# Reordering the first weight and input loads of an eight-core attention kernel

## The chip, the cores and the metric

The kernel runs on all 8 cores of one Trainium2 chip. Each core runs the same program on its own data, and no core waits for another. The metric is the time of one execution in microseconds (us) of device time, taken from the slowest of the eight cores. Of three executions of the kernel before, the median is 105.19 us, the lowest 104.65 us and the highest 105.2 us.

## The reference, cut to what matters

The input `x` is 4 sequences of 512 rows of 128 numbers. It is normalized row by row, then goes through two independent branches whose results are added to `x`:

```python
xn = _layernorm(x, axis=-1)
x = x + _L0_attn_ref(xn, ...) + _L0_ffn_ref(xn, ...)

# main branch: 8 heads of 16, causal attention over all 512 rows, with a rank-one bias
# window branch, two layers:
h = shift_token(x)                 # the upper 64 features come from the row before
q, k, v = jnp.split(h @ wqkv, 3, axis=-1)     # 8 heads of 64: 512 columns each
q = l2norm(q) * qs; k = l2norm(k) * ksc       # then rotary factors
o = local_attention(q, k, v)       # windows of 64 rows and the window before
x = x + o @ wo
h = layernorm(shift_token(x)) @ w1 + b1       # 682 columns, gated by gelu
x = x + (a * gelu(g)) @ w2 + b2
```

All numbers are 32-bit floats. The weights `wqkv` of one layer are 128 rows of 1536 columns: 512 for the queries, 512 for the keys, 512 for the values.

## The kernel before

**Cores and tiles.** Two cores share a sequence; each takes 512 rows of it as four tiles of 128 rows (tile 0 to 3) and delivers 320 rows of the result. The window branch of a core works on tiles 1, 2 and 3, numbered 0, 1 and 2 in the first layer and 3, 4 and 5 in the second.

**What sets the order.** The order is written out by hand: `ORDER` (lines 159 to 183) is one list of steps, and every engine walks the list and does its own part of each step (lines 706, 750, 816, 967 and 1216). Semaphores alone tie the engines together. The list begins, up to the point this text needs, with

```python
stat 0, clear, get 0 0, warm 1 4, xn 0, xT 0, qkv 0 0, get 1 0, xcopy 0, tables 0 0, stat 1, geo, warm 0 12,
get 0 1, xn 1, get 0 2, rot 0 0, xcopy 1, xT 1, rot 0 1, sums 0, add 0 0, add 0 1*, qkv 0 1, tables 0 1,
```

Here `stat g`, `xn g` and `xT g` are the row statistics, the normalization and the transpose of the input tiles of group `g`: group 0 is tile 1 alone (in `xid`, together with an identity matrix), group 1 is tiles 2, 3 and 0 (in `xtok`). `qkv n w` is the product of tile `n` with the query (`w` = 0), key (1) or value (2) weights of its layer. `warm` issues matmuls on a tile of zeros (`spin`) whose result nobody reads: 4 ahead of the first transpose, 12 between `qkv 0 0` and `xT 1`. `geo` prepares the key weights of the main branch on VectorE, and `tables` the rotary tables on GpSimd.

**The loads.** All loads are issued by SyncE in the order of lines 676 to 695, ahead of everything else that engine does, one queue for all. Behind the first input tile (`xid`, line 676) come the query and key weights of the first layer as one load of 1024 columns (line 677, semaphore `s_wf[0]`), the rest of `x` (line 678, `s_x`), small constants, the first rotary table (`rqa`), the main branch's weights (`Wm`), the value weights (line 682, `s_wf[1]`), and then what is needed later.

**Who waits for them.** On TensorE, `qkv 0 0` waits for the query and key weights (line 1260) and for the transposed, shifted first tile `xs` that ScalarE and VectorE copy out (lines 1269 and 1270, copies of lines 828 and 992). `qkv 0 1` and `qkv 0 2` come behind `xT 1`. On VectorE, `stat 1` waits for the rest of `x` (line 971), `geo` behind it for `Wm` and the small constants (lines 1007 and 1008), and `xn 1` behind that for a value that GpSimd computes (line 982) after the first rotary table (line 763). `xT 1` on TensorE waits for `xn 1` (line 1229).

Of the kernel before, what the change touches and what calls it, by code (L numbers as in the profile page):

```python
# [44 lines left out]
INNER = FH * FD  # L45
# [22 lines left out]
def tile_of(n):  # L68

    return n // NTW, TILE0 + n % NTW  # L70
# [193 lines left out]
def build(nc, x_first, x, x_rows, Wqkv, wqkv, small, rope_first, rope, packed_rope, layers, tail, consts, masks, stack_rows, out):  # L264
# [13 lines left out]
    with ExitStack() as ctx:  # L278
        def sb(name, shape, dt=F32):
            return ctx.enter_context(nc.sbuf_tensor(name, shape, dt))  # L280

        def sem(name):
            return ctx.enter_context(nc.semaphore(name))
# [22 lines left out]
        Wf = sb("Wf", [P, DEPTH, 3 * INNER])  # L306
# [77 lines left out]
        s_main = sem("main_in")  # L384
        s_masks = sem("masks_in")
        s_rope = sem("rope_in")
        s_wf = [sem("win_qk_in"), sem("win_v_in")]
        s_small = sem("small_in")
        s_lay = [sem(f"layer_weights_in{l}") for l in range(DEPTH)]
        s_wf1 = sem("win_qkv_in_next")  # L390
# [146 lines left out]
        def rows_of(a, j):  # L537

            first, k, wd, _ = CHUNKS[j]
            return a[first:first + k * wd].rearrange("(t p) d -> p t d", p=wd)  # L540
# [6 lines left out]
        def slots(j):  # L547
            ks = [k for k, _ in slices_of(j)]
            return slice(ks[0], ks[-1] + 1)
# [37 lines left out]
        def add(eng, st):  # L587

            _, n, w = st
            b = n % 2  # L590
            hs = slice(FH * w, FH * w + FH)
            eng.wait_ge(s_rc, 2 * n + w + 1)
            eng.wait_ge(s_rs, 2 * n + w + 1)
            last = ("add", n - 1 - (w and packed(n - 1)), w)
            if n and starred(st) != starred(last):
                eng.wait_ge(s_sum[w], parts(n - 1, w))
            eng.tensor_tensor(qk[:, b, hs, :], qk[:, b, hs, :], rs[:, b, hs, :], ALU.add).then_inc(s_sum[w], 1)  # L597

        def norm(eng, st):

            _, n, w = st
            b = n % 2
            hs = slice(FH * w, FH * w + FH)
            eng.wait_ge(s_rn, n + 1)
            eng.wait_ge(s_sum[w], parts(n, w))
            last = ("norm", n - 1 - (w and packed(n - 1)), w)
            if n and starred(st) != starred(last):
                eng.wait_ge(s_qk[w], parts(n - 1, w))
            eng.tensor_tensor(  # L609
                qk[:, b, hs, :], qk[:, b, hs, :],  # L610
                rn[:, b, hs].rearrange("p (h a) -> p h a", a=1).to_broadcast([P, FH, FD]),
                ALU.mult).then_inc(s_qk[w], 1)
# [61 lines left out]
        @block.sync  # L674
        def _(sp):
            sp.dma_start(xid[:, :, :], x_first).then_inc(s_first, 16)
            sp.dma_start(Wf[:, 0, 0:2 * INNER], wqkv[0, :, 0:2 * INNER]).then_inc(s_wf[0], 16)
            sp.dma_start(xtok[:, :, :], x).then_inc(s_x, 16)
            sp.dma_start(sm[:, :], small).then_inc(s_small, 16)
            sp.dma_start(rqa[:, :], rope_first).then_inc(s_rope, 16)  # L680
            sp.dma_start(Wm[:, :], Wqkv).then_inc(s_main, 16)
            sp.dma_start(Wf[:, 0, 2 * INNER:3 * INNER], wqkv[0, :, 2 * INNER:3 * INNER]).then_inc(s_wf[1], 16)
            sp.dma_start(rqb[:, :], rope).then_inc(s_rope_rest, 16)
            sp.dma_start(cb[:, :, :].bitcast(U16), masks).then_inc(s_masks, 16)
            sp.dma_start(cf[:, :, :], consts).then_inc(s_consts, 16)

            sp.dma_start(stk[KPAD:KM, :, :].bitcast(U16), stack_rows[0:KM - KPAD]).then_inc(s_rows_in, 16)
            sp.dma_start(stq[KPAD:KMAX, :, :].bitcast(U16), stack_rows[KM - KPAD - 1:, :, C0:T]).then_inc(s_rows_in, 16)
            sp.dma_start(lay[:, 0, :], layers[0]).then_inc(s_lay[0], 16)
            sp.dma_start(Wf[:, 1, :], wqkv[1]).then_inc(s_wf1, 16)  # L690
            sp.dma_start(pk[:, :, :], packed_rope).then_inc(s_packed, 16)
            sp.dma_start(lay[:, 1, :], layers[1]).then_inc(s_lay[1], 16)
            sp.dma_start(tl[:, :, :], tail).then_inc(s_tail, 16)
            for j in range(NCK):
                sp.dma_start(xres[0:CHUNKS[j][2], slots(j), :], rows_of(x_rows, j)).then_inc(s_xr, 16)

            def stack(w, p, ready):

                sp.wait_ge(ready, w + 1)
                c0 = FIRST_COL[w]  # L700
                for r_, term in enumerate(TERMS):
                    if term[w] == p:
                        sp.dma_start((stq, stk)[w][MD * r_:MD * (r_ + 1), :, :], part[:, w, p, c0:T])\
                            .then_inc(s_stk, 16)

            for st in steps:
                kind = st[0]

                if kind == "get":
                    _, w, p = st  # L710
                    stack(w, p, (s_p0, s_p1, s_p2)[p])
                elif kind == "mmaxT":

                    sp.wait_ge(s_mmT, 1)
                    sp.dma_start(stq[KMAX:KM, :, :].rearrange("p h (i n) -> p (h i) n", n=P), mmT[0:3 * NTW * MH, :])\
                        .then_inc(s_mst, 16)
                elif kind == "v":

                    n = st[1]
                    l, t = tile_of(n)  # L720
                    i = t - TILE0
                    sp.wait_ge(s_va, n + 1)
                    if i:
                        if l:
                            sp.wait_ge(done["pv"], n - NTW + 1)
                        sp.dma_start(ve[0:WIN, i, :, :], va[0:WIN, i, :, :]).then_inc(s_ve[i], 16)
                    if i + 1 < NTW:
                        if l:
                            sp.wait_ge(done["pv"], n - NTW + 2)
                        sp.dma_start(ve[WIN:P, i + 1, :, :], va[WIN:P, i, :, :]).then_inc(s_ve[i + 1], 16)  # L730
                elif kind == "out":
                    j = st[1]
                    sp.wait_ge(s_yo, j + 1)
                    sp.dma_start(rows_of(out, j), yo[0:CHUNKS[j][2], slots(j), :]).then_inc(s_out, 16)
            sp.wait_ge(s_out, 16 * NCK)
# [475 lines left out]
        def _(pe):  # L1211
# [4 lines left out]
            for st in steps:  # L1216
# [39 lines left out]
                elif kind == "qkv":  # L1256
                    n = st[1]
                    l, t = tile_of(n)
                    if n == 0:
                        pe.wait_ge(s_wf[st[2] // 2], 16)  # L1260
                    if n == NTW:
                        pe.wait_ge(s_wf1, 16)

# [8 lines left out]
                    w = st[2]  # L1272
# [8 lines left out]
                elif kind == "ropeT":  # L1281
                    _, n, w = st
# [8 lines left out]
                elif kind == "score":  # L1291

                    _, n, w = st
# [23 lines left out]
                elif kind == "wT":  # L1317
                    _, n, w = st
# [254 lines left out]
```

## Time and profile before

| | us |
|---|---|
| median of three executions | 105.19 |
| profiled execution, device time | 105.37 |
| its span, slowest core (core 5) | 103.6 |
| its span, fastest core (core 2) | 100.8 |
| TensorE matmul busy on core 5 | 94.9 |
| VectorE, ScalarE, GpSimd busy on core 5 | 76.0, 62.5, 46.5 |

The span runs from the first to the last instruction of a core; the device time of the profiled execution is 1.77 us more than its longest span. The profile is of the slowest core, core 5, unless a row says another. In a row of the timeline the first number is the start in us from the start of the span, the second the time taken; brackets tell how long the engine was idle just before and what ended that. PE is TensorE's matmuls, PEld its weight loads, DVE VectorE, ACT ScalarE, POOL GpSimd, SPq the issuing of a transfer by SyncE. The granted TensorE clock is recorded as 1.000 on all eight cores.

### The profile page before, as it was taken

What the parts mean: (1) busy time and instruction counts of PE and PEld (TensorE: products, weight loads), DVE (VectorE), ACT (ScalarE), POOL (GpSimd) and SP (SyncE); (2) the same over time, 40 slices, a digit from 0 to 9 for tenths busy, and PEclk for the clock granted to TensorE, in tenths of its full rate; (3) what the DMA queues carried; (4) which work ended last, traced back from release to release, by engine and by line L of the source; (5) the groups of instructions that cost most, each with busy time, mean ns of one, the idle gap of its engine ahead of it and who ended that gap; (6) DMA issues with size and microseconds to landing.
All of it is one profiled execution on the core that took longest, in us unless ns stands there. A gap on an engine that the chain in (4) does not pass through costs nothing. (4 is left out here: it accounts for less than half of the span.)

```text
span 103.6 us, 2400 instructions; the slowest of 8 cores (100.8 to 103.6 us)
## 1 busy us (share of the span) xinstructions
PE 94.9 (92%) x775; PEld 68.3 (66%) x775; DVE 76.0 (73%) x198; ACT 62.5 (60%) x187; POOL 46.5 (45%) x58
## 2 busy tenths in 40 slices
PE   6129999999999999899999999999999999999990
PEld 1013354464769688687984686368798789968990
DVE  0326939999996995996999989989978653745621
ACT  3112016586998836664442698989999986329410
POOL 6604282097985600499302044767324883042000
DMA  1899999989974200000000020400000100000002
GB/s 52 103 294 320 277 321 316 302 137 145 126 173 101 51 0 6 0 0 0 6 0 0 9 51 0 101 0 9 0 0 9 36 14 6 0 0 0 0 0 63
DMA packets 5346, 7.85 MB, mean 76 GB/s; under 512 B 834, under 2 KB 4050, under 8 KB 5330
## 3 DMA queue, kind: packets, MB, share of 16 engines
q1 hardware_dynamic: 5335, 7.71, 31.1%
q8 instruction: 6, 0.10, 0.4%
q14 instruction: 5, 0.04, 0.1%
HBM read 5.10 MB, written 0.16 MB: 51 GB/s over the span
## 5 line engine op out<-in xcount | busy, mean ns | idle before, releaser
L1213 PE MATMUL ps<-Wf,xs 128*128 128x512 f32 (+1 forms) x36 | 18.1, 633 | 1.9 <-DMA Wf<-in_wqkv 1.9
L899 ACT ACTIVATE pw<-ps,wmx 128x128 f32<-128x128 f32 (+1 forms) x40 | 13.9, 369 | 3.8 <-DVE wmx L1104 3.7
L609 POOL TENSOR_TENSOR qk<-qk,rn 128x512 f32<-128x512 f32 x10 | 10.7, 1080 | 7.9 <-DVE rn L1064 7.9
L597 POOL TENSOR_TENSOR qk<-qk,rs 128x512 f32<-128x512 f32 x7 | 9.4, 1338 | 8.7 <-DVE rs L1082 4.6
L667 POOL TENSOR_TENSOR pw<-pw,wrec 128x512 f32<-128x512 f32 (+1 forms) x7 | 6.8, 978 | 13.7 <-DVE wrec L1113 13.7
L1213 PE MATMUL ps<-cb 128*128 128x128 bf16 (+3 forms) x58 | 12.3, 242 | 0.0
L1213 PE MATMUL acc<-spin 128*128 128x512 bf16 x32 | 10.8, 487 | 1.0 <-DVE spin L953 1.0
L884 ACT ACTIVATE sq<-ps 128x512 f32<-128x512 f32 x11 | 6.5, 596 | 8.5 <-PE ps L1213 5.4
L1168 DVE TENSOR_REDUCE mmx<-ps 128x1 f32<-128x512 f32 (+2 forms) x18 | 10.6, 624 | 1.0 <-PE ps L1213 0.9
L1213 PEld LDWEIGHTS ps<-kT,bdq 128*128 128x128 f32 x80 | 10.2, 191 | 1.3 <-issue 1.0
L1213 PE MATMUL ps<-kT,bdq 128*128 128x128 f32 (+1 forms) x80 | 10.6, 275 | 0.0
L1213 PEld LDWEIGHTS ps<-Wf,xs 128*128 128x128 f32 (+1 forms) x36 | 5.8, 190 | 4.7 <-DMA Wf<-in_wqkv 2.2
L936 ACT ACTIVATE pm<-ps 128x320 f32<-128x320 f32 (+2 forms) x18 | 8.4, 510 | 0.6 <-PE ps L1213 0.6
L899 ACT ACTIVATION_READ_ACCUMULATOR pw<-ps,wmx 128x1 f32 x40 | 8.5, 212 | 0.0
L1213 PEld LDWEIGHTS acc<-spin 128*128 128x128 bf16 x32 | 3.8, 120 | 6.8 <-issue 4.7
L1077 DVE TENSOR_TENSOR qk<-ps,rt 128x512 f32<-128x512 f32 x11 | 7.5, 685 | 0.4 <-PE ps L1288 0.3
L1104 DVE TENSOR_REDUCE wmx<-ps 128x4 f32<-128x512 f32 (+1 forms) x10 | 6.6, 661 | 1.6 <-PE ps L1213 1.2
L1213 PE MATMUL ps<-hc,lay 128*128 128x192 f32 (+3 forms) x48 | 7.6, 304 | 0.0
L1082 DVE TENSOR_TENSOR rs<-ps,rt 128x512 f32<-128x512 f32 x11 | 7.5, 680 | 0.0
L1047 DVE TENSOR_REDUCE ss<-sq 128x8 f32<-128x512 f32 x11 | 7.0, 677 | 0.0
L1288 PE MATMUL ps<-xid,qk 128*128 128x128 f32 x44 | 6.6, 277 | 0.3 <-POOL qk L609 0.2
L1213 PEld LDWEIGHTS ps<-hc,lay 128*128 128x128 f32 (+1 forms) x48 | 6.5, 179 | 0.4 <-issue 0.3
(130 smaller groups left out, 205.8 us busy)
## 6 DMA issues: line engine op xcount, KB each, us to landing
lay<-in_layers SPq DMA_DIRECT2D x2, 789.0 KB, 10.8
ve<-va SPq DMA_DIRECT2D x8, 128.0 KB, 2.3
Wf<-in_wqkv SPq DMA_DIRECT2D x1, 768.0 KB, 10.7
stk<-part SPq DMA_DIRECT2D x6, 128.0 KB, 4.0
stq<-part SPq DMA_DIRECT2D x6, 96.0 KB, 4.9
Wf<-in_wqkv SPq DMA_DIRECT2D x1, 512.0 KB, 6.4
rqb<-in_rope SPq DMA_DIRECT2D x1, 320.0 KB, 7.8
Wf<-in_wqkv SPq DMA_DIRECT2D x1, 256.0 KB, 7.4
```

The lines of the kernel that those rows point to most:

```text
L597: eng.tensor_tensor(qk[:, b, hs, :], qk[:, b, hs, :], rs[:, b, hs, :], ALU.add).then_inc(s_sum[w], 1)
L609: eng.tensor_tensor(qk[:, b, hs, :], qk[:, b, hs, :], rn[:, b, hs].rearrange("p (h a) -> p h a", a=1).to_broadcast([P, FH, FD]), ALU.mult) ...
L667: eng.tensor_tensor(pw[:, b, w, :, ks], pw[:, b, w, :, ks], wrec[:, b, NP * w:NP * w + NP].rearrange("p (c a) -> p c a", a=1).to_broadcast ...
L899: act.activation(pw[:, b, w, c, keys_of(n)], src[:, c, :], ACT.Exp, bias=wmx[:, b, k:k + 1], accum_out=wsum[:, b, k:k + 1])\
L936: act.activation(pm[:, k % NPM, 0:wd], bank(st, 0)[:, 0:wd], ACT.Exp).then_inc(s_pm, 1)
L1047: dve.tensor_reduce(ss[:, b, hs], sq[:, b, hs, :], AX.X, ALU.add).then_inc(s_ss, 1 + packed(n))
L1077: dve.tensor_tensor(qk[:, b, hs, :], src.rearrange("p (h d) -> p h d", h=FH), rt[:, l, 2 * w, i:i + 1, :].to_broadcast([P, FH, FD]), ALU.m ...
L1082: dve.tensor_tensor(rs[:, b, hs, :].rearrange("p h (a d) -> p h a d", a=2), src.rearrange("p (h a d) -> p h a d", h=FH, a=2)[:, :, ::-1, : ...
L1104: dve.tensor_reduce(wmx[:, b, NP * w:NP * w + NP], src, AX.X, ALU.max, negate=True)\
L1168: dve.tensor_reduce(mmx[:, hs[0]:hs[-1] + 1, I - TILE0], src, AX.X, ALU.max, negate=True)\
L1213: return pe.matmul(o, a, b, start=start, stop=stop)
L1288: i = pe.transpose(o[:, P * c:P * c + P], qk[:, n % 2, h:h + 2, :].rearrange("p h d -> p (h d)"), identf)
```

## The change

The rest of `x` becomes the second load, and the load of query and key weights becomes two loads of 512 columns each, queries first, with a semaphore each. `qkv 0 0` then waits for the query weights alone, `qkv 0 1` for the key weights, `qkv 0 2` for the value weights.

```diff
-        s_wf = [sem("win_qk_in"), sem("win_v_in")]
+        s_wf = [sem(f"win_{w}_in") for w in "qkv"]
...
             sp.dma_start(xid[:, :, :], x_first).then_inc(s_first, 16)
-            sp.dma_start(Wf[:, 0, 0:2 * INNER], wqkv[0, :, 0:2 * INNER]).then_inc(s_wf[0], 16)
             sp.dma_start(xtok[:, :, :], x).then_inc(s_x, 16)
+            for w in range(2):
+                sp.dma_start(Wf[:, 0, INNER * w:INNER * (w + 1)], wqkv[0, :, INNER * w:INNER * (w + 1)])\
+                    .then_inc(s_wf[w], 16)
             sp.dma_start(sm[:, :], small).then_inc(s_small, 16)
             sp.dma_start(rqa[:, :], rope_first).then_inc(s_rope, 16)
             sp.dma_start(Wm[:, :], Wqkv).then_inc(s_main, 16)
-            sp.dma_start(Wf[:, 0, 2 * INNER:3 * INNER], wqkv[0, :, 2 * INNER:3 * INNER]).then_inc(s_wf[1], 16)
+            sp.dma_start(Wf[:, 0, 2 * INNER:3 * INNER], wqkv[0, :, 2 * INNER:3 * INNER]).then_inc(s_wf[2], 16)
...
                     if n == 0:
-                        pe.wait_ge(s_wf[st[2] // 2], 16)
+                        pe.wait_ge(s_wf[st[2]], 16)
```

SyncE's first instructions before, from the start of the program (sizes are partitions x 32-bit numbers a partition; a `Wf` row of 128x1024 is the query and key weights, 128x512 the value weights):

```order
L676 DMA xid<-in_x_first 128x256
L677 DMA Wf<-in_wqkv 128x1024
L678 DMA xtok<-in_x 128x384
L679 DMA sm<-in_small 128x50
L680 DMA rqa<-in_rope_first 128x384
L681 DMA Wm<-in_Wqkv 128x384
L682 DMA Wf<-in_wqkv 128x512
```

And now (the lines from here on stand two further down in the file; the row with x2 is the query and then the key weights):

```order
L676 DMA xid<-in_x_first 128x256
L677 DMA xtok<-in_x 128x384
L679 DMA Wf<-in_wqkv 128x512 x2
L681 DMA sm<-in_small 128x50
L682 DMA rqa<-in_rope_first 128x384
L683 DMA Wm<-in_Wqkv 128x384
L684 DMA Wf<-in_wqkv 128x512
```

The rest of `x` has moved ahead of the weights, and every load from `sm` on is one issue later. TensorE's first instructions before, with the semaphores they wait for (`ps<-Wf,xs` in this order is `qkv 0 0`, `qkv 0 1` and `qkv 0 2`; `ps<-xid,xn` is `xT 0` and then `xT 1`):

```order
L1230 MATMUL ps<-xid,xn 128x128 [waits x_normed,pool_prologue,first_in]
L1213 MATMUL ps<-Wf,xs 128x512 [waits xs_lower_in,xs_upper_in,halo_cleared,win_qk_in]
L1213 MATMUL acc<-spin 128x512 x12
L1230 MATMUL ps<-xid,xn 128x128 [waits x_normed] x3
L1213 MATMUL ps<-Wf,xs 128x512 [waits xs_lower_in,xs_upper_in,halo_cleared,win_qk_in]
L1213 MATMUL ps<-Wf,xs 128x512 [waits xs_lower_in,xs_upper_in,halo_cleared,win_v_in]
```

And now:

```order
L1232 MATMUL ps<-xid,xn 128x128 [waits x_normed,pool_prologue,first_in]
L1215 MATMUL ps<-Wf,xs 128x512 [waits xs_lower_in,xs_upper_in,halo_cleared,win_q_in]
L1215 MATMUL acc<-spin 128x512 x12
L1232 MATMUL ps<-xid,xn 128x128 [waits x_normed] x3
L1215 MATMUL ps<-Wf,xs 128x512 [waits xs_lower_in,xs_upper_in,halo_cleared,win_k_in]
L1215 MATMUL ps<-Wf,xs 128x512 [waits xs_lower_in,xs_upper_in,halo_cleared,win_v_in]
```

No instruction of TensorE has moved; the semaphores of the first two `Wf` products differ.

## Rows read from the trace of the kernel before

**Rows 1.** The page, part 1: busy time of each engine on core 5.
```profile
PE 94.9 (92%) x775; PEld 68.3 (66%) x775; DVE 76.0 (73%) x198; ACT 62.5 (60%) x187; POOL 46.5 (45%) x58
```
**Rows 2.** Span and granted TensorE clock of four of the eight cores.
```profile
core 1: 102.5 us, clock 1.000
core 2: 100.8 us, clock 1.000
...
core 4: 102.1 us, clock 1.000
core 5: 103.6 us, clock 1.000
```
**Rows 3.** Timeline of core 5, from the copied first tile to the second transpose.
```profile
5.72 0.30 DVE L992 COPY xs<-ps 64x128 f32<-64x128 f32 x1 [0.63 <-PE ps L1230]
7.60 2.07 PE L1213 MATMUL ps<-Wf,xs 128*128 128x512 f32 x2 [1.92 <-DMA Wf<-in_wqkv]
9.46 4.83 PE L1213 MATMUL acc<-spin 128*128 128x512 bf16 x12
...
12.88 0.15 PEld L1213 LDWEIGHTS acc<-spin 128*128 128x128 bf16 x1 [0.28 <-issue]
13.31 0.15 PEld L1213 LDWEIGHTS acc<-spin 128*128 128x128 bf16 x1 [0.28 <-issue]
...
14.13 0.49 PE L1230 MATMUL ps<-xid,xn 128*128 128x128 f32 x3
```
**Rows 4.** Timeline of core 4, the same stretch.
```profile
7.65 2.08 PE L1213 MATMUL ps<-Wf,xs 128*128 128x512 f32 x2 [1.91 <-DMA Wf<-in_wqkv]
...
10.80 1.64 PEld L1213 LDWEIGHTS acc<-spin 128*128 128x128 bf16 x8 [0.28 <-issue]
...
12.78 0.49 PE L1230 MATMUL ps<-xid,xn 128*128 128x128 f32 x3
```
**Rows 5.** Timeline of core 2, the same stretch.
```profile
5.86 0.30 DVE L992 COPY xs<-ps 64x128 f32<-64x128 f32 x1 [0.63 <-PE ps L1230]
...
6.38 2.05 PE L1213 MATMUL ps<-Wf,xs 128*128 128x512 f32 x2 [0.56 <-DVE xs L992]
...
11.43 0.49 PE L1230 MATMUL ps<-xid,xn 128*128 128x128 f32 x3
```
**Rows 6.** Timeline of core 5, VectorE and GpSimd ahead of the second transpose.
```profile
9.99 0.30 DVE L1011 TENSOR_TENSOR wdot<-Wm,sm 128x24 f32<-128x24 f32 x1 [0.27 <-DMA Wm<-in_Wqkv]
10.21 0.86 POOL L756 TENSOR_TENSOR rsx<-vpe,mhalf 128x3 f32<-128x3 f32 x1
...
11.24 0.85 DVE L984 TENSOR_SCALAR xn<-xtok,bag,rsx 128x128 f32<-128x128 f32 x3
```
**Rows 7.** Timeline of core 5, issues of three loads on SyncE.
```profile
1.18 0.41 SPq L677 DMA_DIRECT2D Wf<-in_wqkv  x1
...
1.64 0.43 SPq L678 DMA_DIRECT2D xtok<-in_x  x1
...
2.11 0.43 SPq L679 DMA_DIRECT2D sm<-in_small  x1
```
**Rows 8.** Transfers of core 5: count, KB each, us from issue to landing.
```profile
Wf<-in_wqkv SPq DMA_DIRECT2D x1, 512.0 KB, 6.4
...
xtok<-in_x SPq DMA_DIRECT2D x1, 192.0 KB, 6.7
...
xid<-in_x_first SPq DMA_DIRECT2D x1, 128.0 KB, 2.5
...
sm<-in_small SPq DMA_DIRECT2D x1, 25.0 KB, 6.5
```
**Rows 9.** Half-us windows of cores 5, 5, 7; the last column is GB/s.
```profile
4.00:4.50 0.50, 0.00 (x0) 0.00 (x0) 0.00 (x0) 0.00 (x0) 0.35 (x1) 1.00 0.00 0
4.50:5.00 0.50, 0.00 (x0) 0.00 (x0) 0.26 (x1) 0.00 (x0) 0.20 (x1) 1.00 0.06 25
...
5.00:5.50 0.50, 0.36 (x1) 0.18 (x1) 0.00 (x0) 0.00 (x0) 0.00 (x0) 1.00 0.38 65
```

## The prediction

> **What bounds the kernel now.** I read the page first. TensorE's matmuls are busy for 92% of the span of the slowest core and no other engine is above 73% [rows 1]; from the point at which its work gets going TensorE hardly stops. So the question is when it gets going, and that differs from core to core. The list of cores shows spans from 100.8 us (core 2) to 103.6 us (core 5), all with the same recorded clock [rows 2]. I then read the timeline of three cores up to the second transpose, `xT 1`, the first work behind the filler matmuls. It starts at 14.13 us on core 5 [rows 3], 12.78 us on core 4 [rows 4] and 11.43 us on core 2 [rows 5]. Taken from the spans, what follows lasts 103.6 - 14.13 = 89.5, 102.1 - 12.78 = 89.3 and 100.8 - 11.43 = 89.4 us. The rest of the kernel is the same length everywhere: what the start of `xT 1` gains or loses on the slowest core, the span gains or loses in full.
>
> What sets the start of `xT 1` is TensorE's own queue: `qkv 0 0`, then the 12 fillers. Its input is not late: `xn 1` starts at 11.24 us on core 5 and takes 0.85 us [rows 6], so it is complete at 12.09, 2.0 us ahead of `xT 1`. Two things then make a core late.
>
> First, the start of `qkv 0 0`. On core 2 it is at 6.38, released by the VectorE copy of `xs` that began 0.52 us before [rows 5]; the weights were there. On core 5 the same copy began at 5.72, so 6.24 would have been possible, but `qkv 0 0` started at 7.60, after 1.92 us of idle time that the weights' load ended [rows 3]. Core 4 is the same, 7.65 [rows 4].
>
> Second, how long the fillers take. Cores 4 and 5 start `qkv 0 0` within 0.05 us of each other, but `xT 1` follows 5.13 us later on the one and 6.53 us later on the other. On core 5 the fillers' weight loads still follow each other at 13.31 - 12.88 = 0.43 us [rows 3], which for 512 columns is the 1.2 GHz level; on core 4 a run of 8 from 10.80 on takes 1.64 us, 0.21 us each [rows 4], the 2.4 GHz level. The granted clock is recorded as 1.00 in both [rows 2], so the spacing is what shows the level. This difference of 1.4 us cannot come from the load, which was late on both alike.
>
> **The change part by part.** *The load ahead of `qkv 0 0`.* Before, 128 + 512 = 640 KB have to land; now 128 + 192 + 256 = 576 KB, 64 KB fewer. On core 5 the old load landed at 1.18 + 6.4 = 7.6, the rest of `x` behind it at 1.64 + 6.7 = 8.3, and the small constants at 2.11 + 6.5 = 8.6 us [rows 7, 8]. They land one after the other, so 192 KB cost 0.7 us at this point and 64 KB cost 0.24 us. The upper end: over its whole 6.4 us the old load moved 512 KB, at which average 64 KB are 0.8 us; and if the pause described below missed the load altogether, the start would meet its other limit, `xs`, and gain 7.60 - 6.24 = 1.36 us. The lower end: there is one more load in front. The 25 KB of constants took 0.3 us behind `x` where their bytes at `x`'s rate need 0.1, so a load as such costs up to 0.2 us, which leaves nothing of the 0.24. I take 0.24, from the nearest row, the one load of the same size at the same place.
>
> The Trainium skill, in "DMA: Bandwidth & Descriptors", section "Rules for kernel authors", speaks against cutting a load: it wants at least 1 MiB in one DMA for full bandwidth and advises to coalesce. The rows above show 192 KB at 270 GB/s behind a larger load, so here the pieces overlap; by the rule the sum would take the lower end, no gain.
>
> *The pause.* The 512 KB are slow because transfers stop: on core 5 they move 0 GB/s from 4.0 to 4.5 us and 25 from 4.5 to 5.0 [rows 9]. Core 7 has its dip (65 GB/s) at 5.0 to 5.5 us. So it comes at another time on another core; I have no row that ties it to one buffer, and cost its shift at nothing either way. Both ends are in the rivals.
>
> *From `qkv 0 0` to `xT 1`.* If the clock rises as long after the start of `qkv 0 0` as before, the 0.24 us arrive in full. If it rises at the same moment as before, 0.24 / 0.43 more fillers run at the lower level and the same number fewer at the higher, at 0.21 us each: half, 0.12 us. Cores 4 and 5, with one start and two rises, speak for the second; I take the middle, 0.18 us.
>
> The Trainium skill, "TensorE: Matmul & The Clock Gate", Part 1, says that the number of matmuls at the lower level varies from run to run of one kernel with the phase at its start. Cores 4 and 5 agree; by that rule alone the term would be 0.12 us.
>
> *Statistics of the rest of `x`.* They come earlier, but `xn 1` does not: VectorE does `geo` first, which waited for `Wm` until 9.99 us, and GpSimd gives its value from 10.21 to 11.07 [rows 6]. Neither has fewer bytes in front of it. Worth nothing.
>
> *The keys' load.* `qkv 0 1` stands behind `xT 1` at 14.13, and the keys land about when all of the old load did, 7.6 to 8.3 us. Nothing, with some 6 us of cover.
>
> *One issue more on SyncE.* Every load from the constants on is issued 2.11 - 1.64 = 0.47 us later [rows 7]. These loads land over 6 us after issue because they queue behind bytes, which hides it. With no cover, `Wm` and so `xn 1` would come 0.47 us later, inside the 2.0 us of slack on core 5.
>
> *Sum.* 0.18 us off the profiled execution: 105.37 - 0.18 = 105.19. That execution is 0.18 us above the median of the three runs, so against that median of 105.19 I predict 105.0 us.
>
> **The rivals.** *All late cores become early.* If `x` takes the pause and the query weights land behind it before `xs` is ready, every core starts like core 2. Core 5 gains its 1.36 us and is at 102.2; core 1, now the next at 102.5 [rows 2], gains too, and the slowest is whichever has the late clock. With the largest filler stretch seen, 6.53, on a start of 6.4 to 6.6 us, `xT 1` is at 12.93 to 13.13, and with 89.5 us behind it and the 1.77 us by which the profiled execution is longer than its span the time is 104.2 to 104.4 us; I take 104.3. For it: the fast cores show that the load can be early. Against it: the load needs nearly as many bytes as before, and on core 5 it is the bytes behind the pause that make it late, from 5.0 to 7.6 us.
>
> *A second pause in front of the weights.* The queries now stand behind two other loads. If the pause strikes `x` on a late core and the weights meet one of their own, up to the 1.0 us without bytes on core 5 [rows 9] comes on top: 1.0 - 0.24 = 0.76 us later, of which three quarters to all arrive: 105.8 to 105.95 us. It decides from 0.24 us of added pause on. For it: the dips of cores 5 and 7 are an us apart, so a load that stands later in the queue can meet one too. Against it: no row here shows two full stops on one core.
>
> *The gain drowns.* The slowest core is the one with the latest clock; that alone moves `xT 1` by 1.4 us between cores with one start. Then the change of the loads does not show: 105.2 us.
>
> **How the numbers follow.** The small gain and the drowned one are one case in what can be measured: a difference below 0.5% (0.53 us) can't be told from no change in this kernel, whose three runs differ by as much. I give the small gain 0.42, with a range of 104.6 to 105.4 of its own, the drowned one 0.18, the early cores 0.24, the second pause 0.13, and 0.03 to loads costing more by their number than I bound. Faster by more than 0.5% (below 104.66): most of the early cores, 0.22, and the lower edge of the small gain, 0.08: 0.30. Slower by more than 0.5% (above 105.72): most of the second pause and the rest, 0.13. Within: 0.57. The range of 104.2 to 105.7 leaves out part of the early cores and most of the second pause.
>
> **What would show it.** In the new profile: the rest of `x` lands first, and VectorE's statistics of it start right behind the `xs` copies instead of at 8.3 us; `qkv 0 0` on the late cores starts near 7.4 us, released by a `Wf` load; `xT 1` to the end is still 89.3 to 89.5 us; `xn 1` is ready ahead of `xT 1`. I am wrong if `qkv 0 0` starts at 6.2 to 6.8 us on every core (first rival), past 7.8 on one (second), or if the second transpose waits for `xn 1`, which would make the loads behind the new order the bound.

## The result: 0.55% faster

The changed kernel takes 104.17 us (median of 20 runs, 103.41 to 104.86). The kernel before, run 20 times beside it, takes 104.74 us (104.04 to 105.26). The ratio is 0.9945 with a 95% interval of 0.9924 to 0.9966: the change gains some 0.57 us. The median of 105.19 us that the prediction started from was that of the first three of these 20 runs, so 0.45 us of the 1.02 us between 105.19 and 104.17 are the difference between three runs and 20, not the change. Ratios, here and below, leave out executions that took over 1.5% longer than the fastest of their kernel or had one die at a lower clock; medians are of all executions.

The profiled execution of the changed kernel took 104.86 us, with a span of 103.1 us on its slowest core. It is 0.69 us above its median, about as the profiled execution of before is above the median of its 20 runs (105.37 to 104.74, 0.63 us), so the two traces may be compared. The page's part 1 of after, busy time of each engine:

```profile
PE 94.9 (92%) x775; PEld 68.3 (66%) x775; DVE 75.5 (73%) x198; ACT 62.4 (61%) x187; POOL 46.6 (45%) x58
```

Beside [rows 1] no engine does other work than it did. The list of cores of after, span and granted TensorE clock:

```profile
core 3: 101.6 us, clock 0.999
core 4: 103.1 us, clock 1.000
core 5: 101.8 us, clock 1.000
core 6: 102.1 us, clock 1.000
core 7: 100.9 us, clock 1.000
```

The slowest core is now 103.1 us, where it was 103.6 [rows 2]. The timeline of core 4, the slowest of after, from the second load to the second transpose (start, duration, engine, line, operation; in brackets the idle time ahead and what ended it):

```profile
1.17 0.42 SPq L677 DMA_DIRECT2D xtok<-in_x  x1
1.63 0.91 SPq L679 DMA_DIRECT2D Wf<-in_wqkv  x2
2.58 0.43 SPq L681 DMA_DIRECT2D sm<-in_small  x1
...
6.04 0.30 DVE L994 COPY xs<-ps 64x128 f32<-64x128 f32 x1 [0.63 <-PE ps L1232]
...
7.23 2.07 PE L1215 MATMUL ps<-Wf,xs 128*128 128x512 f32 x2 [1.22 <-DMA Wf<-in_wqkv]
9.09 4.83 PE L1215 MATMUL acc<-spin 128*128 128x512 bf16 x12
...
11.45 0.85 DVE L986 TENSOR_SCALAR xn<-xtok,bag,rsx 128x128 f32<-128x128 f32 x3
...
12.51 0.15 PEld L1215 LDWEIGHTS acc<-spin 128*128 128x128 bf16 x1 [0.28 <-issue]
12.93 0.15 PEld L1215 LDWEIGHTS acc<-spin 128*128 128x128 bf16 x1 [0.28 <-issue]
...
13.76 0.49 PE L1232 MATMUL ps<-xid,xn 128*128 128x128 f32 x3
```

This is core 5 of before [rows 3] over again, 0.37 us earlier. `qkv 0 0` waits for its weights until 7.23 us (7.60 before). The fillers still follow each other every 12.93 - 12.51 = 0.42 us late in their row, the 1.2 GHz level. `xT 1` comes 13.76 - 7.23 = 6.53 us behind `qkv 0 0`, as on core 5 of before, and 103.1 - 13.76 = 89.3 us are left behind it. Core 5 of after shows a start that the weights no longer set:

```profile
5.49 0.30 DVE L994 COPY xs<-ps 64x128 f32<-64x128 f32 x1 [0.63 <-PE ps L1232]
...
6.01 2.05 PE L1215 MATMUL ps<-Wf,xs 128*128 128x512 f32 x2 [0.56 <-DVE xs L994]
...
12.32 0.49 PE L1232 MATMUL ps<-xid,xn 128*128 128x128 f32 x3
```

Here the copy of `xs` releases `qkv 0 0`, 0.52 us after it began. This limit moves only with the landing of `x_first`, on which `xs` depends.

### The profile page after: what moved, and what is told of

The parts are those of the page before. It is cut to its first block and busy times, and to the rows that moved or that the text cites. A ratio compares the mean times of both kernels' runs of the same rounds, so it can differ in the third digit from the quotient of the medians.

```text
span 103.1 us, 2401 instructions; the slowest of 8 cores (100.9 to 103.1 us)
## 1 busy us (share of the span) xinstructions
PE 94.9 (92%) x775; PEld 68.3 (66%) x775; DVE 75.5 (73%) x198; ACT 62.4 (61%) x187; POOL 46.6 (45%) x58
```

## The experiments

Three theories stood against each other. The first: the KB that have to land up to the weights of `qkv 0 0` decide, and the order and number of loads matter only through them. The second: it is `x` that is early, or the load that is shorter as such. The third: the phase in which the clock rises sets the slowest core, and the loads are worth little beside it. In the expectations the first is called A or L and the third P; B, C and D are forms of the second. Since one profile of one execution scatters (the mean start of `qkv 0 0` over eight cores was 6.93 us in the first profile of before, and 6.62 and 6.54 in two later kernels with the same loads), the profiles are summed up in a table at the end of this section.

**The two halves of the change apart, and an order in between.** The three ran on one chip with the kernel before (104.45 us there). With `x` second but the weights in one load:

```diff
             sp.dma_start(xid[:, :, :], x_first).then_inc(s_first, 16)
-            sp.dma_start(Wf[:, 0, 0:2 * INNER], wqkv[0, :, 0:2 * INNER]).then_inc(s_wf[0], 16)
             sp.dma_start(xtok[:, :, :], x).then_inc(s_x, 16)
+            sp.dma_start(Wf[:, 0, 0:2 * INNER], wqkv[0, :, 0:2 * INNER]).then_inc(s_wf[0], 16)
```

> Only the order is changed: the rest of x second, then the query and key weights as one load of 512 KB, as before. Theory A (bytes in front decide): 832 KB have to land before the first product instead of 640, so qkv 0 0 starts 0.7 us later than before (7.6 on the mean of the cores, 8.3 at most, against 6.9 and 7.65) and the time is 0.5 to 0.7 us above before, ratio 1.005 to 1.007. Theory B (a stop of all transfers that ends at about 5 us on every core decides, and x slips through ahead of it): the 512 KB come after the stop, qkv 0 0 at 7.0 to 7.5 on the mean, ratio 1.000 to 1.004. If the whole gain of the change were in x coming early, the ratio would be 0.995 as for the change.

Measured: 105.17 us, ratio 1.0061 [1.0038, 1.0084]. The timeline of its core 7, where the start is latest:

```profile
5.49 0.30 DVE L992 COPY xs<-ps 64x128 f32<-64x128 f32 x1 [0.63 <-PE ps L1230]
...
7.87 2.07 PE L1213 MATMUL ps<-Wf,xs 128*128 128x512 f32 x2 [2.42 <-DMA Wf<-in_wqkv]
...
14.06 0.49 PE L1230 MATMUL ps<-xid,xn 128*128 128x128 f32 x3
```

`xs` is as early as anywhere, and `qkv 0 0` still waits 2.42 us for its weights, behind 832 KB. `x` alone in front makes the kernel slower, by the 0.5 to 0.7% expected if the KB decide; the mean start, 7.30 us, is earlier than the 7.6 expected with that.

With the weights cut in two, and `x` behind them (this edit and the next are shown against the changed kernel):

```diff
             sp.dma_start(xid[:, :, :], x_first).then_inc(s_first, 16)
-            sp.dma_start(xtok[:, :, :], x).then_inc(s_x, 16)
             for w in range(2):
                 sp.dma_start(Wf[:, 0, INNER * w:INNER * (w + 1)], wqkv[0, :, INNER * w:INNER * (w + 1)])\
                     .then_inc(s_wf[w], 16)
+            sp.dma_start(xtok[:, :, :], x).then_inc(s_x, 16)
```

> Only the cut is done: query weights, key weights, then the rest of x. Theory A: 384 KB in front instead of 576 with the change, so qkv 0 0 is limited by the xs copy on every core (6.0 to 6.6 us); faster than the change by 0.2 to 0.4 us, ratio to before 0.990 to 0.993. Theory B: part of the query weights passes ahead of the stop, the rest lands at 5.3 to 5.8 us, the same limit and ratio. Theory C (the change gains because what stands behind the first tile in the queue are short rows that let xid land early): xid as early as with the change needs rows of 1.5 KB, here they are 2 KB; the xs copies lie between before (5.93 on the mean) and the change (5.63), and the ratio is at or above the change's 0.9945.

Measured: 103.88 us, ratio 0.9945 [0.9919, 0.9972]: the cut alone gains what the whole change gains, and less than the 0.990 to 0.993 expected. The timeline of its core 0:

```profile
6.11 0.30 DVE L994 COPY xs<-ps 64x128 f32<-64x128 f32 x1 [0.63 <-PE ps L1232]
...
6.63 2.04 PE L1215 MATMUL ps<-Wf,xs 128*128 128x512 f32 x2 [0.56 <-DVE xs L994]
7.10 0.68 DVE L975 BATCH_NORM_STATS2 bst<-xtok 128x6 f32<-128x128 f32 x3 [0.30 <-DMA xtok<-in_x]
...
13.01 0.49 PE L1232 MATMUL ps<-xid,xn 128*128 128x128 f32 x3
```

On this core, as on all eight, `xs` releases `qkv 0 0`; the weights landed at 4.70 us on the mean, 1.54 us ahead of the mean start of 6.24. So most of what the cut saves goes unused. A later kernel with the same loads in front (the cut alone in another order of work, below) has 5.14 and 6.12 us. This idle room is where the 192 KB of `x` fit in the changed kernel: on the mean of the profiles they move the weights' landing from 4.92 to 6.07 us, and the start from 6.18 to 6.26.

With `x` between the two halves:

```diff
-            sp.dma_start(xtok[:, :, :], x).then_inc(s_x, 16)
-            for w in range(2):
-                sp.dma_start(Wf[:, 0, INNER * w:INNER * (w + 1)], wqkv[0, :, INNER * w:INNER * (w + 1)])\
-                    .then_inc(s_wf[w], 16)
+            sp.dma_start(Wf[:, 0, INNER * 0:INNER * 1], wqkv[0, :, INNER * 0:INNER * 1]).then_inc(s_wf[0], 16)
+            sp.dma_start(xtok[:, :, :], x).then_inc(s_x, 16)
+            sp.dma_start(Wf[:, 0, INNER * 1:INNER * 2], wqkv[0, :, INNER * 1:INNER * 2]).then_inc(s_wf[1], 16)
```

> Query weights second, the rest of x third, key weights fourth. Theories A and B: qkv 0 0 as in the run with the cut only (limited by the xs copy), x lands 0.9 us earlier than there, which nothing waits for since xn 1 waits for Wm: the same ratio as the cut alone, within 0.002. Theory C: the same as the cut alone too, as the load behind xid is the same. A clear difference between the two would say that the place of x or of the key weights matters by a way that none of the theories has.

Measured: 104.24 us, ratio 0.9976 [0.9943, 1.0008]. In its profile `qkv 0 0` starts at 6.16 us on the mean, `xs` releasing it, as with the cut alone, so the same gain was due, within 0.002. The measured one is smaller by 0.003, but the two intervals overlap. Over the runs that the ratios use the mean span of a core is 101.41 us here, 101.45 with the cut alone and 101.77 before, which speaks for the same gain; no reason for a difference shows in the trace. It stays unclear.

**The change once more, and the clock moved forward.** The changed kernel a second time, on the chip of the three runs above:

> The change as it is, on one chip with the two runs below. Both theories: ratio to before 0.9945 within its interval (0.992 to 0.997); spans of single cores about as far on the mean as before's (101.7 against 101.8 us on the chip of the last runs), but a narrower spread, so that the slowest of eight comes down.

Measured: 104.05 us, ratio 0.9959 [0.9924, 0.9993]. The gain is there again. In this execution the latest `qkv 0 0` was at 6.54 us.

Then five more fillers ahead of `qkv 0 0`, in the time in which TensorE waits for `x_first`, once in the changed kernel and once in the kernel before:

```diff
-stat 0, clear, get 0 0, warm 1 4, xn 0, xT 0, qkv 0 0, get 1 0, xcopy 0, tables 0 0, stat 1, geo, warm 0 12,
+stat 0, clear, get 0 0, warm 1 9, xn 0, xT 0, qkv 0 0, get 1 0, xcopy 0, tables 0 0, stat 1, geo, warm 0 12,
```

> The change with 9 fillers instead of 4 ahead of the first transpose, so that TensorE is busy from 1.0 to 4.8 us instead of to 2.9. Theory P (the moment at which the clock rises is what spreads the cores, and the load only moves inside that): the fillers behind qkv 0 0 run at 0.21 us from the start on most cores, xT 1 no longer follows qkv 0 0 by 5.0 to 6.5 us but waits for xn 1, and starts at 10.8 to 11.9 us on all; spans 100.2 to 101.5 us, ratio 0.983 to 0.988. Theory L (the load's landing is what the change gains by, whatever the clock does): the spans keep their spread, ratio within 0.003 of the change's.

> The kernel before with 9 fillers instead of 4 ahead of the first transpose. Theory P: qkv 0 0 still starts at 6.2 to 7.7 us, but with 1.0 us for itself and 2.6 us for the fillers xT 1 could start at 11.3 at the latest, where xn 1 is ready at 10.3 to 12.2; so xn 1 is the bound here too, and the ratio is within 0.003 of the run with the change and early fillers: the change is then worth nothing. Theory L: the two runs stay 0.5% apart.

Measured: the changed kernel with them 103.22 us, ratio 0.9887 [0.9839, 0.9936]; the kernel before with them 103.73 us, 0.9934 [0.9901, 0.9966]. The first is the fastest kernel of this study, below both kernels of the comparison. Core 3 of the changed kernel with early fillers:

```profile
0.98 4.02 PE L1215 MATMUL acc<-spin 128*128 128x512 bf16 x9 [0.98 <-DVE spin L955]
...
6.29 1.12 PE L1215 MATMUL ps<-Wf,xs 128*128 128x512 f32 x2 [0.80 <-DMA Wf<-in_wqkv]
7.25 2.77 PE L1215 MATMUL acc<-spin 128*128 128x512 bf16 x12
...
10.82 0.86 DVE L986 TENSOR_SCALAR xn<-xtok,bag,rsx 128x128 f32<-128x128 f32 x3 [0.16 <-POOL rsx L758]
11.22 0.84 PE L1232 MATMUL ps<-xid,xn 128*128 128x128 f32 x3 [1.20 <-DVE xn L986]
```

`qkv 0 0` takes 1.12 us where it took 2.07, and the 12 fillers 2.77 where they took 4.83: TensorE is at its 2.4 GHz level before `qkv 0 0` starts. The cover is gone, too: `xT 1` now waits 1.20 us for `xn 1`. On core 6 of the same execution the level rose only later:

```profile
6.70 2.08 PE L1215 MATMUL ps<-Wf,xs 128*128 128x512 f32 x2 [1.04 <-DMA Wf<-in_wqkv]
...
11.98 0.49 PE L1232 MATMUL ps<-xid,xn 128*128 128x128 f32 x3
```

That core is the slowest of its execution. The moment at which the clock rises is worth 0.7% in the kernel before, and so is a cause of its own. Beside it the two kernels still differ by 103.73 - 103.22 = 0.5 us, but the intervals of their ratios overlap (0.9901 to 0.9936).

Not all of that 0.5 us need come from the loads. With early fillers the mean granted clock of a core is sometimes 0.983. Counting each core of each run, that holds for 21 of 96 in the kernel before with them, for 3 of 48 in the changed kernel with them, and for none of 96 in the changed kernel without them. In the kernel before with early fillers the spans of these cores are 101.69 us on the mean and the others' 101.00, and in 6 of the 12 runs the slowest core is one of them. The changed kernel's run of 104.80 us, which its ratio leaves out, is slowest on such a core too. Where in the kernel the clock is lower then, no profile shows. Among the other cores the mean spans with early fillers are 100.88 us (change) and 101.00 us (before), 0.12 us apart, where without early fillers they are 0.33 us apart (101.48 and 101.81). So with the earlier rise most of what the loads gain on the mean core seems gone, and whether the change still shortens the slowest one is not shown.

**Which transfers meet the stop.** Two kernels, each run once, follow the pause in the transfers, which the windows of before showed on cores 5 and 7 [rows 9]. In the changed kernel it comes at about the same time; core 4 by half-us windows (last column GB/s):

```profile
3.00:3.50 0.50, 0.00 (x0) 0.00 (x0) 0.00 (x0) 0.02 (x1) 0.50 (x1) 1.00 2.28 141
3.50:4.00 0.50, 0.00 (x0) 0.00 (x0) 0.34 (x2) 0.00 (x0) 0.35 (x1) 1.00 0.21 4
4.00:4.50 0.50, 0.00 (x0) 0.00 (x0) 0.29 (x2) 0.00 (x0) 0.02 (x1) 1.00 0.00 0
4.50:5.00 0.50, 0.00 (x0) 0.00 (x0) 0.00 (x0) 0.00 (x0) 0.50 (x1) 1.00 0.44 172
```

On all eight cores of this profile no byte moves from 4.0 to 4.5 us. In the profile of before that holds for cores 1 and 5 alone; cores 0, 2 and 7 never fall below 99 GB/s in a half us between 3 and 5 us. Core 2 before, and then now:

```profile
4.00:4.50 0.50, 0.00 (x0) 0.00 (x0) 0.14 (x1) 0.00 (x0) 0.21 (x1) 1.00 0.59 116
```

```profile
4.00:4.50 0.50, 0.00 (x0) 0.00 (x0) 0.00 (x0) 0.00 (x0) 0.49 (x1) 1.00 0.00 0
```

So the pause is not on every core, and not the same on both sides of the change. The first of the two kernels holds back every load behind the first until that one has landed:

```diff
             sp.dma_start(xid[:, :, :], x_first).then_inc(s_first, 16)
+            sp.wait_ge(s_first, 16)
             sp.dma_start(xtok[:, :, :], x).then_inc(s_x, 16)
```

> The change, with SyncE waiting for the first tile's landing (2.8 to 3.6 us) ahead of all further loads. If the stop of the transfers belongs to a time after the start (it ended at 4.8 to 5.3 us on all cores in all orders so far), nothing is in flight during most of it: x lands at 5.3 to 5.8, the query weights at 6.3 to 7.0, qkv 0 0 like the change's. If the stop belongs to the stream (it comes some 200 KB behind the first tile), it moves by about 2 us with the loads: no bytes for about a us between 5 and 7, and qkv 0 0 not before 8.0.

Measured: 104.37 us in one run (before 104.61 on this chip), too few for a verdict on the time. Core 4 by windows:

```profile
5.50:6.00 0.50, 0.00 (x0) 0.00 (x0) 0.47 (x3) 0.27 (x1) 0.00 (x0) 1.00 2.47 238
6.00:6.50 0.50, 0.08 (x1) 0.08 (x1) 0.50 (x3) 0.00 (x0) 0.00 (x0) 1.00 0.69 25
6.50:7.00 0.50, 0.50 (x1) 0.42 (x2) 0.47 (x5) 0.00 (x0) 0.00 (x0) 1.00 0.01 4
7.00:7.50 0.50, 0.50 (x2) 0.07 (x1) 0.30 (x3) 0.00 (x0) 0.00 (x0) 1.00 0.74 266
```

On this core the stop has moved from 3.5 to 4.5 us to 6.0 to 7.0 us: it is not tied to a moment of the program. Nor is it tied to a count of bytes: 0.64 MB have moved ahead of it here (by 6.14 us), 0.35 MB in the changed kernel (by 3.5 us). On cores 1 and 7 no half us from 5.5 to 7.5 us is below 120 GB/s. The weights land at 6.49 us on the mean, 0.42 us later than in the change, though their loads are issued 1.6 us later. And `x_first` lands at 2.8 to 2.9 us on all eight cores, where it lands at 2.8 to 3.6 us in the four profiles with the loads of the change and at 2.9 to 3.9 in the three with those of before: what is queued behind a load delays it.

The second puts two other loads, `rqa` and `Wm`, 384 KB, between `x` and the weights:

```diff
             sp.dma_start(xtok[:, :, :], x).then_inc(s_x, 16)
+            sp.dma_start(rqa[:, :], rope_first).then_inc(s_rope, 16)
+            sp.dma_start(Wm[:, :], Wqkv).then_inc(s_main, 16)
             for w in range(2):
...
             sp.dma_start(sm[:, :], small).then_inc(s_small, 16)
-            sp.dma_start(rqa[:, :], rope_first).then_inc(s_rope, 16)
-            sp.dma_start(Wm[:, :], Wqkv).then_inc(s_main, 16)
```

> The change with the first rotary table and the main weights (384 KB) moved ahead of the query weights. If the stop of the transfers belongs to the weights' buffer, it comes when their load begins, at 5 us or later, and x, table and main weights pass without one, all landed by 5.0 us. If it comes about 1.5 to 2 us after the stream has begun, whatever is in it, it strikes the table and the main weights at 3.6 to 5 us, and the query weights land at 7.0 to 7.8; time 0.5 to 1.0 us above the change's.

Measured: 105.89 us in one run (before 104.59 on this chip, 105.28 at most in 29 runs). That is 1.3 us above before; the expectation, 0.5 to 1.0 us above the change, comes to about 0.5. Core 6 by windows, and the start of `qkv 0 0` on core 0, 0.01 us ahead of the latest:

```profile
3.50:4.00 0.50, 0.00 (x0) 0.00 (x0) 0.06 (x1) 0.00 (x0) 0.42 (x2) 1.00 0.28 46
4.00:4.50 0.50, 0.00 (x0) 0.00 (x0) 0.00 (x0) 0.00 (x0) 0.49 (x1) 1.00 0.08 12
4.50:5.00 0.50, 0.00 (x0) 0.02 (x1) 0.35 (x1) 0.00 (x0) 0.00 (x0) 1.00 0.73 215
```

```profile
8.45 2.08 PE L1215 MATMUL ps<-Wf,xs 128*128 128x512 f32 x2 [2.32 <-DMA Wf<-in_wqkv]
```

On this core the stop is at the same time as in the changed kernel, with other buffers in flight, so it is not tied to the buffer of the weights or of `x`. Cores 0 and 1 of this run have none: no half us between 3 and 5 us is below 175 GB/s. The weights land at 7.87 us on the mean. What causes the stop stays open.

**The same bytes in front with the order changed.** If the KB decide, the new order with 640 KB in front must be as slow as the old:

```diff
-            for w in range(2):
-                sp.dma_start(Wf[:, 0, INNER * w:INNER * (w + 1)], wqkv[0, :, INNER * w:INNER * (w + 1)])\
-                    .then_inc(s_wf[w], 16)
+            for w, (c0, c1) in enumerate(((0, 640), (640, 2 * INNER))):
+                sp.dma_start(Wf[:, 0, c0:c1], wqkv[0, :, c0:c1]).then_inc(s_wf[w], 16)
```

> The change, but the weights are cut at column 640 instead of 512: the first product now waits for 128 + 192 + 320 = 640 KB, exactly as many as before, with x second as in the change. Theory A (only the KB in front count): the weights' load lands at 6.4 to 6.6 us on the mean of the cores, as before's (6.4 to 6.6 in three profiles, against 5.9 to 6.4 with the change), qkv 0 0 starts at 6.6 to 6.9, and the ratio to before is 0.998 to 1.002. Theory D (that x passes ahead of the stop, or that the rows are shorter, gains something beyond the KB): it lands like the change's, 5.9 to 6.2, ratio 0.994 to 0.997.

Measured: 104.46 us, ratio 0.9985 [0.996, 1.001]. Its core 4:

```profile
5.50 0.30 DVE L993 COPY xs<-ps 64x128 f32<-64x128 f32 x1 [0.63 <-PE ps L1231]
...
6.54 2.07 PE L1214 MATMUL ps<-Wf,xs 128*128 128x512 f32 x2 [1.07 <-DMA Wf<-in_wqkv]
```

`x` is second, the weights are two loads, and the gain is gone: `qkv 0 0` waits for the weights again, although `xs` is early. The interval overlaps those of the change (0.9924 to 0.9966 and 0.9924 to 0.9993), but the mean start of `qkv 0 0` (6.52 us, 6.26 in the change) points the same way, and so does the run with 832 KB in front. The first theory is the one that the runs bear out best: the gain of the change is in the main the 64 KB fewer in front of `qkv 0 0`, and neither the early `x` nor the number of loads. A smaller part can come by another way: `x_first` lands at 3.09 us on the mean of the four profiles with the loads of the change and at 3.32 of the three of before, `xs` is 0.16 us earlier, and `xs` is what releases `qkv 0 0` on 12 of the 32 cores of the change. No run parts the two, but the kernel cut at column 640 has `xs` as early and gained 0.15%, not 0.5%.

**The second transpose freed.** Since `xT 1` with early fillers waits for `xn 1`, and `xn 1` for work that stands ahead of it on VectorE and needs `Wm`, an order in which `xn 1` needs `x` alone should make the early `x` worth something. It was run with the loads of the changed kernel, of the cut alone and of before, all three with early fillers, and with 9 fillers in place of 12 ahead of `xT 1`:

```diff
-stat 0, clear, get 0 0, warm 1 4, xn 0, xT 0, qkv 0 0, get 1 0, xcopy 0, tables 0 0, stat 1, geo, warm 0 12,
-get 0 1, xn 1, get 0 2, rot 0 0, xcopy 1, xT 1, rot 0 1, sums 0, add 0 0, add 0 1*, qkv 0 1, tables 0 1,
+stat 0, clear, get 0 0, warm 1 9, xn 0, xT 0, qkv 0 0, get 1 0, xcopy 0, stat 1, warm 0 9,
+get 0 1, xn 1, tables 0 0, get 0 2, rot 0 0, xcopy 1, xT 1, geo, rot 0 1, sums 0, add 0 0, add 0 1*, qkv 0 1, tables 0 1,
```

> The change with early fillers (9) and with the order changed so that xn 1 waits for x alone: geo comes behind xT 1, the first rotary tables behind GpSimd's value for xn 1, and 9 instead of 12 fillers stand ahead of xT 1. If xn 1 waiting for the main weights is what bounds the cores whose clock is up early, then x (there at 3.6 to 5.5 us) lets xn 1 start at about 8.4 and xT 1 at 9.1 to 10.7; with the same 89.4 us behind it the ratio to before is 0.975 to 0.983. If the work behind xT 1 waits for the tables or for geo instead, what follows xT 1 grows by as much as xT 1 gains and the ratio stays at 0.987 to 0.990.

> The same order with the cut alone: x behind the query and key weights. x lands at 6.7 to 7.6 us instead of 3.6 to 5.5, so xn 1 starts at 9.4 to 9.8. If the early x is worth something once xn 1 does not wait for the main weights, xT 1 is 0.3 to 1.0 us later than in the run above on the cores whose clock is up early, ratio 0.002 to 0.006 above it. If the query weights' landing is all that matters, it is equal to it or below.

> The same order with the loads of before: one load of query and key weights, then x. qkv 0 0 at 6.0 to 7.6, x at 6.0 to 8.3, xn 1 at 8.8 to 10.6. Both the late product and the late x then reach xT 1 in full on some core: ratio 0.006 to 0.010 above that of the change in this order. If the change's 0.5% came from the main weights and tables landing earlier, which nothing waits for here ahead of xT 1, the two are equal.

Measured: 103.92 us, 0.9932 [0.9908, 0.9956] with the loads of the change; 104.31 us, 0.9981 [0.9956, 1.0005] with the cut alone; 105.26 us, 1.0048 [1.0016, 1.008] with the loads of before. Core 3 of the first:

```profile
5.93 1.12 PE L1215 MATMUL ps<-Wf,xs 128*128 128x512 f32 x2 [0.62 <-DMA Wf<-in_wqkv]
...
8.86 0.75 PE L1232 MATMUL ps<-xid,xn 128*128 128x128 f32 x3
...
12.04 0.43 DVE L1013 TENSOR_TENSOR wdot<-Wm,sm 128x24 f32<-128x24 f32 x1
```

`xT 1` is at 8.86 us, 2.4 us earlier than with early fillers alone, and the gain does not arrive: the span of this core is 101.5 us, so 92.6 us follow where 90.0 do on core 3 with early fillers alone. The work on `Wm` now begins at 12.04 us, and behind `xT 1` TensorE waits 1.01 us for VectorE (`rs`) and 1.14 us for GpSimd (`qk`). Both ways in which the expectation let it go promised more than that. As a version it is worse than the fillers alone. As a comparison it points to an early `x` worth 0.5% against the cut alone in such an order (the two intervals just touch), and the cut 0.7% against before (they do not).

The profiles of all load orders beside each other, read from the timelines of the eight cores (mean over the cores; of the cut alone, the change and before, over two, four and three kernels with the same loads in front, whatever their fillers):

| loads up to the weights of `qkv 0 0` | KB | weights landed, us | start of `qkv 0 0`, mean (latest core), us | ratio |
|---|---|---|---|---|
| cut alone | 384 | 4.92 | 6.18 (6.51) | 0.9945 |
| queries, `x`, keys | 384 | 4.54 | 6.16 (6.46) | 0.9976 |
| the change | 576 | 6.07 | 6.26 (6.73) | 0.9945, 0.9959 |
| before | 640 | 6.49 | 6.70 (7.31) | 1 |
| `x` second, cut at column 640 | 640 | 6.44 | 6.52 (6.95) | 0.9985 |
| `x` second, uncut | 832 | 7.26 | 7.30 (7.87) | 1.0061 |
| weights behind two more loads | 960 | 7.87 | 7.91 (8.46) | one run |

The landing time rises with the KB in front; rows with the same KB differ by 0.38 us and less, whatever their order and number of loads. Profiles of the same loads differ as much: 4.70 and 5.14 us with the cut alone, 5.89 to 6.44 in the change, 6.42 to 6.61 before. Below some 6.2 us the start no longer follows, since `xs` sets it there.

## Why the prediction missed

The forecast was 105.0 us with a range from 104.2; the time is 104.17. About half of the distance to 105.0 is the starting point: the median of three runs, 105.19, where 20 runs gave 104.74. A gain of 0.18 from there would have been 104.56. The other 0.39 us are the gain itself, 0.57 in place of 0.18. Step by step:

- *What follows `xT 1` lasts 89.3 to 89.5 us.* Held on the cores where the fillers set `xT 1`: 103.1 - 13.76 = 89.3 on core 4 of after. It has an exception: on one early core of after, core 3, `xT 1` is already released by `xn 1`, and 101.6 - 11.60 = 90.0 us follow. The prediction named that as a sign of being wrong; it does not set the time here, as core 4 is slower by 1.5 us. On core 3 `xn 1` stands behind VectorE's wait for `Wm`, and `xT 1` behind `xn 1`:

```profile
6.12 2.07 PE L1215 MATMUL ps<-Wf,xs 128*128 128x512 f32 x2 [0.66 <-DMA Wf<-in_wqkv]
...
9.91 0.33 DVE L1013 TENSOR_TENSOR wdot<-Wm,sm 128x24 f32<-128x24 f32 x1 [2.59 <-DMA Wm<-in_Wqkv]
...
11.20 0.86 DVE L986 TENSOR_SCALAR xn<-xtok,bag,rsx 128x128 f32<-128x128 f32 x3
11.60 0.84 PE L1232 MATMUL ps<-xid,xn 128*128 128x128 f32 x3 [0.20 <-DVE xn L986]
```

- *The load ahead of `qkv 0 0`: 64 KB fewer are 0.24 us.* This step failed, and it is a term mis-sized, not a mechanism missed. The landing moved by 6.49 - 6.07 = 0.42 us, the mean start by 6.70 - 6.26 = 0.44, and the latest start of the eight, which sets the time, by 7.31 - 6.73 = 0.58. These are means of three and four profiles that scatter by up to 0.6 us, so they are rough, but all three are above 0.24. The 0.24 came from the rows of `x` behind the old load [rows 8], at 192 KB in 0.7 us. By the table a later stretch of the stream is as cheap as that (from 640 to 832 KB the weights land 0.77 us later, 0.26 us per 64 KB), an earlier one dearer (from 384 to 576 KB 1.15 us, 0.38 per 64 KB), but single profiles scatter by half a us. Sorting the cores by the stop suggests why. In the three profiles of before 11 of 24 cores have a half us below 50 GB/s between 3 and 5 us; their weights land at 6.92 us on the mean, those of the other 13 at 6.12. In the four profiles of the change 26 of 32 cores have one and land at 6.11, the other 6 at 5.90. So among cores with a stop the weights come 0.81 us earlier, among cores without one 0.22 us, close to the prediction's upper end of 0.8 and to its value of 0.24: by this reading it took the smooth price for cores that meet the stop. That is a sorting of traces after the fact, not an experiment, and it does not come out everywhere: with the cut at column 640 the 4 cores with such a half us land at 6.22 us and the 4 others at 6.67. That the term is too small is measured; that the stop is the reason is not shown.
- *The lower end, up to 0.2 us for one load more.* No run shows such a price: 640 KB in three loads (cut at column 640) land at 6.44 us, in two at 6.49, though one profile scatters by more than 0.2. The cut of 512 KB into two loads gained 0.55%, as the consumer needs only the first of the two, and what counts is when that half lands. The Trainium skill, "DMA: Bandwidth & Descriptors", section "Rules for kernel authors", asks for 1 MiB and more in one DMA for bandwidth and for coalescing many small transfers; the measurement here goes the other way.
- *The pause costs nothing either way.* The term was put at nothing because nothing tied the pause to one buffer, and nothing does. But the pause is not the same on both sides: by the sorting above 26 of 32 cores meet it with the new loads, 11 of 24 with the old. If it costs the 0.8 us that the cores of before show, meeting it more often took back part of what 64 KB fewer gained, and the mean landing moved by 0.42 us and not by 0.81. No run parts these two.
- *From `qkv 0 0` to `xT 1`: three quarters of the gain arrive.* It agrees as far as runs can tell. In the second comparison (the change once more) the mean span of a core fell by 101.81 - 101.48 = 0.33 us (21 and 12 runs), three quarters of 0.44, and the slowest core by 102.73 - 102.28 = 0.45 us, three quarters of 0.58. Starts and spans come from different executions, so this is a consistent sum and not a measurement of the factor. In the one profile of after the stretch goes from 5.02 us on core 0 to 6.53 on core 4. The Trainium skill, "TensorE: Matmul & The Clock Gate", Part 1, says that the number of matmuls at the lower level varies from run to run. These stretches, which differ from core to core within one run, agree with that; the half of the gain that the prediction worked out by it is less than these sums give.
- *Statistics of `x` earlier, the keys' load, one more issue: nothing.* Held. The statistics start at 6.1 to 6.7 us, and `xn 1` is where it was (11.45 us on core 4, 11.24 before [rows 6]). The keys land at 7.0 to 8.4 us, far ahead of `qkv 0 1`. The constants' issue is at 2.58 us, 0.47 later than before [rows 7].
- *The rivals.* "All late cores become early" was to show itself by starts of 6.2 to 6.8 us on every core. In three of the four profiles with the loads of the change the latest start is 6.45 to 6.70 us, in the first 7.23. So this rival, with a chance of 0.24, describes the starts of most executions better than the likeliest case did. Its 104.3 us lies near the measured 104.17 in part by luck, as 0.45 us of the way is the starting point; its gain of 0.9 us was too large, since it was reckoned from one execution of before in which three cores started past 7.5 us. In the two later profiles with the old loads the latest start was 7.05 and 7.24 us. "A second pause" did not come: no start in the four profiles is past 7.23 us. "The gain drowns" fell with the two intervals below 1.

What was right: the direction, and the mechanism of an earlier `qkv 0 0` on the late cores. What the sum also lacked: it was priced on the one core that was slowest in one profile. The time is the slowest of eight, and a start that the weights set can be shortened only down to the limit that `xs` sets, so a shorter load moves the late cores most. The spans agree with that (0.45 us on the slowest core, 0.33 on the mean); the starts do too (0.58 and 0.44), within their scatter.

## What to carry to other kernels

Price bytes in front of a consumer from rows that include whatever stalls the stream at that place, not from the smooth rate behind the stall, and let the range reach to the larger price where the two differ. Before a load is moved or cut, find the second limit of the instruction that waits for it (here the copy of `xs`): savings beyond it are free room, in which another load can be put at no cost that shows in the time, as `x` was here. When the time is the slowest of several cores, reckon the gain of the latest core over several executions, and not from the one that a single profile shows. A median of three runs was 0.45 us off here, almost the size of the effect.

## What the hardware showed that was not expected

- On many cores transfers stop for up to an us early in the stream (4 and 0 GB/s from 3.5 to 4.5 us on core 4 of after). In the profile of before cores 1 and 5 have a half us without a byte, and cores 0, 2 and 7 none below 99 GB/s between 3 and 5 us. The stop moved by about 2.5 us on core 4 when the stream was held back, and struck other buffers when these stood there. Its cause is open.
- A load is delayed by those queued behind it: `x_first`, 128 KB, lands at 2.8 to 2.9 us alone on all eight cores of one run, and up to 3.9 us with others behind it.
- The granted clock is recorded as 1.00 also where the spacing of the fillers (0.42 us in place of 0.21) shows the lower level, so only the spacing tells the level here. Five more fillers ahead of `qkv 0 0` brought the higher level forward on most cores, and they were worth about as much as the change: 0.7% in the kernel before. With them a core's mean granted clock was 0.983 in 21 of 96 cases in that kernel, with spans 0.7 us longer on the mean; without them it was so in none of 96 in the changed kernel.
